# Edge weights in a PSUM bank, and two aggregate banks instead of three, in a graph network kernel

### What is the reference?

```python
Q = (h @ Wq.T + bq).reshape(-1, H, DH)          # H = 4 heads, DH = 64
K = (h @ Wk.T + bk).reshape(-1, H, DH)
V = (h @ Wv.T + bv).reshape(-1, H, DH)
scores = jnp.einsum('ehd,egd->ehg', Q[src], K[tgt]) / jnp.sqrt(jnp.float32(DH))
attn = jax.nn.softmax(scores, axis=-1)           # 4 x 4 weights for each edge
msg = jnp.einsum('ehg,egd->ehd', attn, V[tgt]).reshape(-1, HID)
...
return jax.ops.segment_sum(proj, src, num_segments=n_nodes)
```

### What was edited?

The normalized weights `at_s` (128 x 128 numbers in float32) lie in bank 7 instead of SBUF. `aggregate` and `add` take banks 5 and 6 in turn, and the counts of `chain_b` are moved by one, so that an aggregation waits for the adds of the pair two before it instead of three.

```diff
-        at_s = sb("at_s", [P, 2 * GP, H, H])
...
+        n_at = 2 * GP * H * H
+        at_s = bank[7][:, 0:n_at].rearrange("p (t g h) -> p t g h", g=H, h=H)
...
-                         (S.agg_done, PAIRS), (S.score_read, 4), (S.att_ready, LAG), (S.chain_b, LAG + 2), (S.chain_a, LAG)):
+                         (S.agg_done, PAIRS), (S.score_read, 4), (S.att_ready, LAG), (S.chain_b, LAG + 1), (S.chain_a, LAG)):
...
                         dve.wait_ge(S.agg_done, at[q + PAIRS - LAG])
-                        dve.wait_ge(S.chain_b, at[q + 1])
+                        dve.wait_ge(S.chain_b, at[q])
...
-                                      bank[5 + p % 3][u * DH:(u + 1) * DH, 0:DH].rearrange("p (s h) -> p h s", h=H),
+                                      bank[5 + p % 2][u * DH:(u + 1) * DH, 0:DH].rearrange("p (s h) -> p h s", h=H),
...
-                dve.wait_ge(S.chain_b, at[LAG + 1])
+                dve.wait_ge(S.chain_b, at[LAG])
...
-                             ins = mm(bank[5 + p % 3][r:r + DH, 0:DH], kv[:, b, u, D + g * DH:D + (g + 1) * DH],
+                             ins = mm(bank[5 + p % 2][r:r + DH, 0:DH], kv[:, b, u, D + g * DH:D + (g + 1) * DH],
```

### What does the profiler show before the change?

The page is one execution under the profiler, slowest core; times in us unless marked ns, Lnnn a source line. Parts: engine busy times, 40 slices in busy tenths (PEclk is TensorE's granted clock), DMA queues, the critical chain, the costliest instruction groups (busy, mean ns, idle before and its releaser), DMA issues.

```text
span 3847.9 us, 98387 instructions
## 1 busy us (share of the span) xinstructions
PE 3456.1 (90%) x32589; PEld 2680.7 (70%) x32590; DVE 2612.3 (68%) x6732; ACT 2189.5 (57%) x6662; POOL 2346.6 (61%) x2354
## 2 busy tenths in 40 slices
PE   6887959999999898999999988999999988859998
PEld 3444747777777666777777755777777766659998
DVE  7887348888888756888888854888888874331111
ACT  4999745556566455665556636666666542224443
POOL 3777037777777426777777724777777752224453
PEclk9998979999999899999999989999999997669999
DMA  2000346767777437777767724777777753236664
GB/s 75 1 1 1 123 128 197 200 200 200 200 200 199 126 111 211 200 199 199 200 200 200 199 88 151 199 198 199 198 200 198 197 161 117 86 125 180 187 182 118
DMA packets 231295, 611.20 MB, mean 159 GB/s; under 512 B 52352, under 2 KB 96269, under 8 KB 222862
## 3 DMA queue, kind: packets, MB, share of 16 engines
q0 software_dynamic: 161376, 477.59, 45.2%
q1 hardware_dynamic: 69822, 132.43, 10.2%
HBM read 562.97 MB, written 47.19 MB: 159 GB/s over the span
## 4 chain that ended last, share of the span: by engine, by line
PE 30%; DMA 19%; POOL 17%; issue 17%; DVE 3%; ACT 0%; POOLq 0%; DVEq 0%; ACTq 0%
DMA arena<-kv_d,gidx 18%; POOL arena L525 17%; PE bank L1657 5%; PE bank L1669 5%; PE bank L1467 4%; PE bank L1444 3%; PE bank L1428 2%; PE bank L1501 2%; PE bank L1502 1%; PE bank L1422 1%; PE bank L1549 1%; PE bank L1457 1%; PE bank L1561 1%; PE bank L1547 1%; PE bank L1507 1%
## 5 line engine op out<-in xcount | busy, mean ns | idle before, releaser
L525 POOL DMA_INDIRECT arena<-kv_d,gidx x1764 | 1780.8, 1010 | 732.7 <-issue 487.7
L1457 PEld LDWEIGHTS bank<-qbd,kt_s 128*128 128x128 f32 x7056 | 940.0, 194 | 23.5
L1457 PE MATMUL bank<-qbd,kt_s 128*128 128x128 f32 x7056 | 933.9, 275 | 0.0
L1444 PE MATMUL bank<-ident,arena 128*128 128x128 f32 x3528 | 701.3, 287 | 182.8 <-DMA arena<-kv_d,gidx 162.7
L1220 ACT ACTIVATE kt_s<-bank 128x512 f32<-128x512 f32 x882 | 523.4, 593 | 552.8 <-PE bank L1444 550.4
L761 DVE TENSOR_REDUCE sc<-bank 128x32 f32<-128x512 f32 x882 | 610.3, 692 | 116.1 <-PE bank L1457 78.7
L1444 PEld LDWEIGHTS bank<-ident,arena 128*128 128x128 f32 x3528 | 401.7, 142 | 369.3 <-DMA arena<-kv_d,gidx 340.5
L787 DVE TENSOR_TENSOR att<-at_s,arena 128x512 f32<-128x512 f32 x882 | 610.8, 692 | 57.3 <-DVE at_s L780 36.7
L1467 PE MATMUL bank<-att,arena 128*64 128x64 f32 x14112 | 610.8, 230 | 19.1 <-DVE arena L804 19.1
L1467 PEld LDWEIGHTS bank<-att,arena 128*64 128x64 f32 x14112 | 488.8, 138 | 166.1 <-issue 145.1
L804 DVE TENSOR_TENSOR arena<-bank,arena 64x64 f32 x1764 | 393.7, 223 | 221.9 <-DVE arena L804 110.5
(11 more groups left out here) (239 smaller groups left out, 4012.7 us busy)
## 6 DMA issues: line engine op xcount, KB each, us to landing
arena<-in_pack SPq DMA_DIRECT2D x56, 1030.0 KB, 5.1
arena<-kv_d,gidx POOLq DMA_INDIRECT x1764, 3.7
kv_d<-arena SPq DMA_DIRECT2D x50, 256.0 KB, 2.0
xin<-hid_d SPq DMA_DIRECT2D x75, 128.0 KB, 2.0
arena<-in_w SPq DMA_DIRECT2D x8, 1024.0 KB, 6.3
kv_d<-arena SPq DMA_DIRECT2D x5, 1280.0 KB, 5.2
hid_d<-arena SPq DMA_DIRECT2D x50, 128.0 KB, 2.0
rec_d<-arena POOLq DMA_INDIRECT x241
```

The source lines that it names most:

```text
L525: pool.indirect_dma_start(kv[:, t // UB, t % UB, :], None, kv_d, bass.IndirectOffsetOnAxis(gidx[:, h, t - h * HT:t - h * HT + 1], 0),).the ...
L1444: ins = pe.transpose(bank[3 + p % 2][:, o:o + P], kv[:, t // UB, t % UB, c * P:(c + 1) * P], ident[:, :])
L1457: ins = mm(bk[:, o:o + P], kt_s[:, p % 2, u, c, :], qbd[:, p % 4, u, :], start=False, stop=(c == KC - 1), skip_group_check=True)
```

### How fast was the old version?

| | |
|---|---|
| median of 3 runs | 3846.69 us (3842.84 to 3849.98) |
| profiled execution, its own time | 3849.67 us |
| its span in the profile | 3847.9 us |
| TensorE matmul busy | 3456.1 us (90%) |
| VectorE busy | 2612.3 us (68%) |
| ScalarE busy | 2189.5 us (57%) |
| GpSimd busy | 2346.6 us (61%) |
| gathers of edges, GpSimd | 1764, 1780.8 us busy, 1010 ns each |
| maximum of the scores (L761) | 882, 610.3 us busy |
| spread (L787) | 882, 610.8 us busy |
| adds (L804) | 1764, 393.7 us busy |

### What was expected?

Nearly everything was taken as full in the edge phases, with VectorE setting the pace; 44 to 55 us of new VectorE idling less 14 us gave about 38 us slower, 3885 us, 8 times in 10 between 3836 and 3945.

### Did it help?

Change in run time: +0.63%.

The kernel takes 3871.04 us after the change (median of 8 runs, 3865.84 to 3876.17) and 3846.93 us before it (8 runs): ratio 1.0063, 95% interval 1.0052 to 1.0074, so 24.1 us slower.

A forecast was written before the change was run, and what follows sets the result against it.

The forecast's parts named there:

- VectorE is full in the edge phases, and hardly ever waits for scores: Edge phases, 882 pairs at 2.56 us: VectorE busy 84.2 of 100 us, the rest mostly small gaps between dependent instructions.
- The wait of the aggregation is mostly TensorE's lead: Edge phases: with two banks an aggregation would wait 1.14 us for VectorE's adds, mostly using up TensorE's lead.
- The loop over two TensorE steps is longer than two short VectorE steps: Edge phases: add back to VectorE about 4.4 us against 4.1 to 4.2 us; VectorE idles 220 times, 44 to 55 us.
- The way around: From an add over two TensorE steps, through aggregation and scores, back to VectorE: about 4.4 us.
- A TensorE step: One step of TensorE in the edge phases, put at 2.47 us as part of the way back to VectorE.
- Handing over: Passing work between VectorE and TensorE on the way around, put at about 0.05 us.
- Reading the weights from PSUM gains 16 ns a pair: VectorE's spread in the edge phases: 692 ns from SBUF against 676 ns for the key-bias add; 14 us gained in all.
- Late gathers may add a little: GpSimd's gathers in the edge phases: late ones, which TensorE could absorb with its lead, may add a little; no size given.

### Why was the prediction right, and where its sizes were off?

The main cause: with two aggregate banks, an aggregation must wait for the adds of two pairs before instead of three; it stands ahead of the scores of its step in TensorE's order, so VectorE, which sets the pace in the edge phases, now waits for scores about once in four pairs (231 times instead of 45, 106.2 us instead of 78.7 us). Two banks with the weights left in SBUF took 3869.2 us against 3845.6 us for the kernel before, the same ratio of 1.0063 as the whole change (3871.0 us against 3846.9 us). With the whole change in place and only the scores moved ahead of the aggregation, it took 3841.2 us. The same move in the kernel before, with its three banks, took only 3.6 us off (3842.0 us).

- **VectorE is full in the edge phases, and hardly ever waits for scores.** This held. (A pair was put at 2.56 us, from 78 gathers in 100 us; 229 gathers in 300 us give 2.62 us. The sum did not use it.) Over the whole kernel its idle time before the maxima and adds grew by 23 us (116.1 to 137.1 and 221.9 to 224.1 us), its busy time stayed (2612.3 and 2611.8 us), and the kernel got 24 us longer.
- **The wait of the aggregation is mostly TensorE's lead.** The forecast said that an aggregation would have to wait about 1.1 us and that most of it costs nothing. This held. After the change TensorE waits 323 us for the adds, in 306 times, and the kernel pays 24 us. With the scores moved ahead it still waited 258 us, and paid nothing.
- **The loop over two TensorE steps is longer than two short VectorE steps.** This was the core of the forecast and the trace after shows it: 4.35 us around against 4.14 us. The way around had been put at 4.4 us, and two of its terms were mis-sized in opposite directions. A TensorE step was put at 2.47 us, from a step that held waits for gathers, and is 2.26 us when the rows are there. Handing over was put at 0.05 us; it is 0.15 us from the add to the aggregation and 0.04 us from the scores to VectorE. The forecast had VectorE idle 0.2 to 0.25 us in each four pairs, 44 to 55 us, and took 52 us into its sum. Measured were 0.17 us a time. VectorE's short waits at that place came to 38 us after the change but had been 7 us before it, which the forecast left out, and its waits for scores grew by 27.5 us in all.
- **Reading the weights from PSUM gains 16 ns a pair.** This step failed. The forecast took 14 us off, from an add of two float32 operands, one of them in a bank, that took 676 ns where the spread took 692. The spread then took 691 ns, and writing the weights to the bank 300 instead of 292 ns: 1.1 us won and 1.7 us lost. The add took 675 ns in either kernel, so the 16 ns belong to that instruction and not to the bank. The Trainium skill, in "Perfetto Trace Analysis", section "Optimizing Scalar/DVE Operations", gives VectorE about 60 ns of overhead on SBUF and about 125 ns on PSUM. No such difference is to be seen here, with one operand in either and the other in SBUF: 692 and 691 ns.
- **Late gathers may add a little.** This failed too, without a price: TensorE's waits for gathered rows fell from 162.7 us to 33.5 us, most likely as TensorE comes for them later.

The forecast of 38 us more was thus 52 us of idling less 14 us of gain. The runs showed 27.5 us more of waiting for scores and no gain, and the kernel got 24 us longer. The mechanism was right; that 38 came as near to 24 as it did owes something to two errors of opposite sign.

### What carries over to other kernels?

With a ring of buffers between two busy engines, follow the loop from the release of a buffer through the other engine's steps back to the first, and compare it with the shortest run of steps it has to fit into, not with the mean step: a pair took 2.62 us on average here, so two mean steps (5.24 us) would have left room for the 4.35 us around, and two short ones (4.14 us) did not. A large wait on an engine (323 us) says little of the cost (24 us); what counts is whether the instruction that waits stands ahead of one that the pacing engine needs, and reordering two calls gave the lost bank back. Take the price of a moved operand from the same instruction, or leave it at nothing.

### What did the runs show of the hardware?

A gather that GpSimd issues while VectorE multiplies two operands in SBUF takes longer. Before the change (timeline):

```profile
1200.87 0.69 DVE L787 TENSOR_TENSOR att<-at_s,arena 128x512 f32<-128x512 f32 x1
...
1201.17 1.21 POOL L525 DMA_INDIRECT arena<-kv_d,gidx  x1 [0.30 <-issue]
...
1202.69 0.95 POOL L525 DMA_INDIRECT arena<-kv_d,gidx  x1 [0.30 <-PE bank L1467]
...
1202.96 0.69 DVE L787 TENSOR_TENSOR att<-at_s,arena 128x512 f32<-128x512 f32 x1
```

The issue that starts within a spread takes 1.21 us and ends 0.82 us after the spread's end; the one that starts first takes 0.95 us, and the spread within it 0.69 us as ever. In the trace before, 293 issues took over 1.05 us. Of these 292 began within a spread, and each ended 0.81 to 0.84 us after that spread's end, whatever part of it had been left. Over all 1764 gathers the minimum, the median and the longest, before and after:

```profile
L525 POOL DMA_INDIRECT arena<-kv_d,gidx x1764: 942/949/1465, 531.7 to 3146.2; - x196
```

```profile
L526 POOL DMA_INDIRECT arena<-kv_d,gidx x1764: 941/949/1054, 531.7 to 3165.2; - x196
```

The long ones are gone with the weights in PSUM (mean 951 ns; 996 ns in the kernel that had two banks but the weights in SBUF, 1010 ns before). The Trainium skill states in "SBUF — State Buffer", section "SBUF: two separate sides", that a VectorE instruction with two SBUF inputs and a GpSimd instruction that reads SBUF exclude each other by a lock on a shared pair of ports; the trace agrees for an issue that comes second, with 0.26 us more in the one above. It does not for a spread that comes second: in 592 cases its median is 0.69 us. The shorter issues saved GpSimd 104 us of busy time and the kernel nothing. With two banks in both, the kernel took 3871.0 us with the weights in PSUM and 3869.2 us with them in SBUF; with the scores ahead of the aggregation, two banks and the weights in PSUM took 3841.2 us, and three banks with the weights in SBUF 3842.0 us.

The other surprise was the clock. With one aggregate bank TensorE idled between its steps (busy for 173 of 300 us), and the granted clock of that stretch was 0.85. The kernel before was busy for 280 of 300 us at 0.99. Eight score matmuls took 1.05 us at a granted clock of 1.00 (2.4 GHz) and 1.91 us at 0.50 (1.2 GHz). That added about 0.5 us to each pair on top of the longer wait.
